# A two-layer graph network on one core: another order of work in the node stages between and after the layers

### What does this kernel compute?

```python
h = silu(edge_scalars @ Wfc1 * c);  w = h @ Wfc2 * c          # weights of each edge, 192 of them
f = lin(x, Wl1) * a                                           # node table, gathered by edge_src
msg = products(w, f[edge_src], edge_sh)                       # scalars 96, vectors 96 x 3
agg = segment_sum(msg, edge_dst, n)                           # layer 0: divided by the count
# layer 0
x = layernorm(x + lin(x, Wsc) * a + (agg_s @ Wa * a) * (lin(agg, Wl2) * a))
# layer 1, on the x of layer 0
angle = 0.1 * (agg_s @ W3) * a / sqrt(96)
x = layernorm(x + cos(angle) * lin(x, W_sc) * a + sin(angle) * lin(agg, W2) * a)

def layernorm(x):  return (x - mean(x)) / sqrt(var(x) + 1e-5)
```

### Which lines change?

Between the layers TensorE runs `conv_products` of two groups ahead, the second of them behind the transposes of a group and ahead of its table products; ScalarE normalises a group ahead of writing out the table tiles of the group before it; ahead of the last transposes stand two filling products instead of three. In both stages the inverse deviation takes four VectorE instructions instead of five, and the offset one as before. Behind the second layer the deviations of groups 1 and 2, and of 3 and 4, are taken together, the factors come one or two groups of sums later, ScalarE makes a square root of a constant behind the sines, VectorE normalises the first two tiles of the last group, and the last group is stored in two halves. `node_sums` is the former `node_group` up to the variance. In `angles` one instruction is gone behind the cosine factors; those lines and the new semaphore are left out here.

```diff
+BATCHES = (tuple((j,) for j in range(NG)), ((0,), (1, 2), (3, 4), (5,), (6,)))
...
+def batches_before(l, j):
+    return sum(b[-1] < NG * l + j for b in (*BATCHES[0], *(tuple(NG + i for i in b) for b in BATCHES[1])))
+
+def columns(l, batch):
+    t = [i for j in batch for i in tiles_of(ORDER[j])]
+    return slice(t[0], t[-1] + 1)
...
             layer_loads(1)
             n_out = 0
             for j, g in enumerate(ORDER):
+                t = tiles_of(g)
+                if j == NG - 1:
+                    sp.wait_ge(s_x1v, 1)
+                    sp.dma_start(out_v[:, t[0]:t[2], :], XY[:, t[0]:t[2], :]).then_inc(s_out, 16)
+                    sp.wait_ge(s_x1, NG + j + 1)
+                    sp.dma_start(out_v[:, t[2]:t[-1] + 1, :], XY[:, t[2]:t[-1] + 1, :]).then_inc(s_out, 16)
+                    n_out += 2
+                    continue
                 sp.wait_ge(s_x1, NG + j + 1)
-                t = tiles_of(g)
                 if t[-1] < NT - 1:
                     sp.dma_start(out_v[:, t[0]:t[-1] + 1, :], XY[:, t[0]:t[-1] + 1, :]).then_inc(s_out, 16)
                     n_out += 1
...
+            def deviation(l, batch):
+                c = columns(l, batch)
+                act.wait_ge(s_var, NG * l + batch[-1] + 1)
                 act.activation(dev[:, c], var[:, c], ACT.Sqrt).then_inc(s_sqrt, 1)
-            def normed(l, j):
-                act.wait_ge(s_inv, NG * l + j + 1)
-                for i in tiles_of(ORDER[j]):
+            def normed(l, j, tiles):
+                act.wait_ge(s_inv, batches_before(l, j) + 1)
+                for i in tiles:
                     ins = act.activation(XY[:, i, :], XY[:, i, :], ACT.Identity, scale=inv_dev[:, i:i + 1],
                                          bias=offset[:, i:i + 1])
...
             def between_layers():
                 for j in range(NG):
-                    deviation(0, j)
+                    deviation(0, (j,))
+                    normed(0, j, tiles_of(ORDER[j]))
                     if j > 0:
                         table_1(j - 1)
-                    normed(0, j)
                     columns_of(j)
                 table_1(NG - 1)
                 for j in range(NG):
...
                 act.wait_ge(s_reduced, 1)
                 act.activation(sin_r, rest, ACT.Sin)
                 act.activation(sin_half, rest, ACT.Sin, scale=0.5).then_inc(s_sin, 1)
+                act.activation(sig[0:CH, 0, 0:1], zero_col[:, :], ACT.Sqrt)
                 for j in range(3):
                     self_scaled(j)
-                for j in range(NG):
-                    deviation(1, j)
-                    if j + 3 < NG:
-                        self_scaled(j + 3)
-                    normed(1, j)
+                deviation(1, (0,))
+                self_scaled(3)
+                normed(1, 0, tiles_of(ORDER[0]))
+                self_scaled(4)
+                deviation(1, (1, 2))
+                self_scaled(5)
+                normed(1, 1, tiles_of(ORDER[1]))
+                normed(1, 2, tiles_of(ORDER[2]))
+                self_scaled(6)
+                deviation(1, (3, 4))
+                normed(1, 3, tiles_of(ORDER[3]))
+                normed(1, 4, tiles_of(ORDER[4]))
+                deviation(1, (5,))
+                deviation(1, (6,))
+                normed(1, 5, tiles_of(ORDER[5]))
+                normed(1, 6, tiles_of(ORDER[6])[2:])
...
-                vec.wait_ge(s_sqrt, NG * l + j + 1)
+            def node_factors(l, batch):
+                c, done = columns(l, batch), batches_before(l, batch[0])
+                mean = moments[:, c, 0:1].rearrange("p i o -> p (i o)")
+                vec.wait_ge(s_sqrt, done + 1)
                 vec.reciprocal(inv_a[:, c], dev[:, c]).then_inc(s_newton, 1)
-                vec.wait_ge(s_newton, n_c + 1)
-                vec.tensor_tensor(inv_b[:, c], inv_a[:, c], inv_a[:, c], ALU.mult).then_inc(s_newton, 1)
-                vec.wait_ge(s_newton, n_c + 2)
+                vec.wait_ge(s_newton, 4 * done + 1)
+                vec.scalar_tensor_tensor(out=inv_b[:, c], in0=inv_a[:, c], scalar=-0.5, in1=inv_a[:, c], op0=ALU.mult,
+                                         op1=ALU.mult).then_inc(s_newton, 1)
+                vec.wait_ge(s_newton, 4 * done + 2)
                 vec.tensor_tensor(inv_c[:, c], inv_b[:, c], var[:, c], ALU.mult).then_inc(s_newton, 1)
-                vec.wait_ge(s_newton, n_c + 3)
-                vec.tensor_scalar(inv_b[:, c], inv_c[:, c], -0.5, 1.5, ALU.mult, ALU.add).then_inc(s_newton, 1)
-                vec.wait_ge(s_newton, n_c + 4)
-                vec.tensor_tensor(inv_dev[:, c], inv_a[:, c], inv_b[:, c], ALU.mult).then_inc(s_newton, 1)
-                vec.wait_ge(s_newton, n_c + 5)
+                vec.wait_ge(s_newton, 4 * done + 3)
+                vec.scalar_tensor_tensor(out=inv_dev[:, c], in0=inv_c[:, c], scalar=1.5, in1=inv_a[:, c], op0=ALU.add,
+                                         op1=ALU.mult).then_inc(s_newton, 1)
+                vec.wait_ge(s_newton, 4 * done + 4)
                 vec.scalar_tensor_tensor(out=offset[:, c], in0=mean, scalar=-1.0, in1=inv_dev[:, c],
                                          op0=ALU.mult, op1=ALU.mult).then_inc(s_inv, 1)
+            def last_normed():
+                vec.wait_ge(s_inv, batches_before(1, NG))
+                for i in tiles_of(ORDER[NG - 1])[:2]:
+                    ins = vec.tensor_scalar(XY[:, i, :], XY[:, i, :], inv_dev[:, i:i + 1], offset[:, i:i + 1],
+                                            ALU.mult, ALU.add)
+                ins.then_inc(s_x1v, 1)
+            def between_layers():
+                for j in range(NG):
+                    node_sums(0, j)
+                    node_factors(0, (j,))
+                self_rows()
+            def after_layers():
+                angles()
+                node_sums(1, 0)
+                node_sums(1, 1)
+                node_factors(1, (0,))
+                node_sums(1, 2)
+                node_sums(1, 3)
+                node_factors(1, (1, 2))
+                node_sums(1, 4)
+                node_sums(1, 5)
+                node_factors(1, (3, 4))
+                node_sums(1, 6)
+                node_factors(1, (5,))
+                node_factors(1, (6,))
+                last_normed()
...
             def between_layers():
                 pe.wait_ge(s_wready, 6)
                 conv_products(0, 0)
+                conv_products(0, 1)
                 for j in range(NG):
-                    if j + 1 < NG:
-                        conv_products(0, j + 1)
                     if j == NG - 1:
                         pe.wait_ge(s_v, NG - 1)
-                        junk_products(3, 3)
+                        junk_products(2, 3)
                     transposes(j)
-                    if j == NG - 1:
+                    if j + 2 < NG:
+                        conv_products(0, j + 2)
+                    elif j == NG - 1:
                         junk_products(1, 3)
                     pe.wait_ge(s_xT, j + 1)
                     if j > 0:
```

More of the change, by code:

```diff
@@ L227, in gnn @@
         s_x1 = sem("s_x1")
+        s_x1v = sem("s_x1v")
         s_f1 = sem("s_f1")
@@ L718, in edge_steps, with node_sums @@
                         add_further(l, s - 1, 1 - k, base[q])
-            def node_group(l, j):
+            def node_sums(l, j):
                 t = tiles_of(ORDER[j])
@@ L723, in node_group @@
                 c = slice(t[0], t[-1] + 1)
-                n_a, n_b, n_c = (NG * l + j) * 4, NG * j, (NG * l + j) * 5
                 vec.wait_ge(s_conv, NG * l + j + 1)
@@ L763, in node_group @@
                 vec.tensor_scalar(var[:, c], square, 1e-5, None, ALU.add).then_inc(s_var, 1)
-                vec.wait_ge(s_var, NG * l + j + 1)
-                vec.wait_ge(s_sqrt, NG * l + j + 1)
+            def node_factors(l, batch):
+                c, done = columns(l, batch), batches_before(l, batch[0])
+                mean = moments[:, c, 0:1].rearrange("p i o -> p (i o)")
+                vec.wait_ge(s_sqrt, done + 1)
                 vec.reciprocal(inv_a[:, c], dev[:, c]).then_inc(s_newton, 1)
-                vec.wait_ge(s_newton, n_c + 1)
@@ L807, in angles @@
                 then(vec.tensor_tensor(sign_b, sign_a, sign_a, ALU.mult))
-                then(vec.tensor_scalar(sign, sign_b, -2.0, 1.0, ALU.mult, ALU.add))
+                then(vec.tensor_scalar(sign, sign_b, 4.0, -2.0, ALU.mult, ALU.add))
+                then(vec.scalar_tensor_tensor(out=sign_b, in0=sign, scalar=-0.5, in1=a_conv[:, :], op0=ALU.mult,
+                                              op1=ALU.mult))
                 vec.wait_ge(s_sin, 1)
                 then(vec.tensor_tensor(sign_a, sin_half, sin_half, ALU.mult))
-                then(vec.tensor_scalar(sign_a, sign_a, -2.0, 1.0, ALU.mult, ALU.add))
-                then(vec.tensor_tensor(c_self[:, :], sign_a, sign, ALU.mult))
```

(9 more changed lines are left out.)

### What did one profiled run look like?

The page is one execution under the profiler, slowest core; times in us unless marked ns, Lnnn a source line. Parts: engine busy times, 40 slices in busy tenths (PEclk is TensorE's granted clock), DMA queues, the critical chain, the costliest instruction groups (busy, mean ns, idle before and its releaser), DMA issues.

```text
span 2125.7 us, 57020 instructions
## 1 busy us (share of the span) xinstructions
PE 1905.8 (90%) x17407; PEld 1612.4 (76%) x17408; DVE 1677.3 (79%) x4502; ACT 1487.0 (70%) x5259; POOL 1510.9 (71%) x1593
## 2 busy tenths in 40 slices
PE   9999899899898898988889989889899899898896
PEld 7787777777787777777777777777777777777776
DVE  5788888888888888887658888888888888888875
ACT  3687777777777777776457777777777777777764
POOL 4677777777777777777247777777777777777761
PEclk6999999999999999999999999999999999999998
DMA  6233333333333333333123333333333333333321
GB/s 185 70 76 75 74 73 76 73 74 75 74 73 74 75 74 73 75 73 74 26 63 77 73 76 73 74 74 75 73 75 74 74 73 76 73 74 74 74 65 39
DMA packets 162759, 158.02 MB, mean 74 GB/s; under 512 B 85699, under 2 KB 136312, under 8 KB 162714
## 3 DMA queue, kind: packets, MB, share of 16 engines
q0 software_dynamic: 75264, 128.55, 25.2%
q1 hardware_dynamic: 83914, 26.36, 5.2%
q10 hardware_dynamic: 3536, 2.52, 0.4%
HBM read 151.19 MB, written 6.10 MB: 74 GB/s over the span
## 4 chain that ended last, share of the span: by engine, by line
DVE 22%; issue 21%; POOL 18%; PE 17%; DMA 16%; ACT 3%; DVEq 2%; POOLq 1%; ACTq 0%; SPq 0%
POOL e_src L364 18%; DMA e_src<-ftab,idx 16%; PE PS L883 9%; DVE msg L702 3%; DVE hot L604 3%; DVE t L675 3%; PE PS L875 3%; DVE p L699 2%; DVE msg L709 2%; DVE hT L659 2%; PE PS L866 2%; DVE msg L701 1%; DVE msg L706 1%; PE PS L933 1%; ACT e_sh L409 1%
## 5 line engine op out<-in xcount | busy, mean ns | idle before, releaser
L364 POOL DMA_INDIRECT e_src<-ftab,idx x1568 | 1483.1, 946 | 515.7 <-issue 471.9
L883 PEld LDWEIGHTS PS<-hot,msg 128*97 128x97 f32 x12544 | 1136.8, 169 | 300.4 <-issue 174.1
L883 PE MATMUL PS<-hot,msg 128*97 128x97 f32 x12544 | 1196.7, 254 | 157.2 <-ACT msg L416 82.1
L416 ACT ACTIVATE msg<-p,sh 128x64 f32<-128x64 f32 x3136 | 790.7, 335 | 407.2 <-DVE p L699 406.9
L409 ACT ACTIVATE e_sh<-e_src,sh 128x160 f32<-128x160 f32 x1568 | 539.7, 416 | 6.5 <-DMA e_src<-ftab,idx 1.0
L667 DVE TENSOR_TENSOR em<-e_src,PS 128x384 f32<-128x384 f32 x392 | 217.0, 554 | 280.3 <-DMA e_src<-ftab,idx 279.2
L875 PE MATMUL PS<-w_sb,hT 64*128 64x192 f32 x3136 | 368.2, 352 | 33.5 <-DVE hT L659 17.1
L875 PEld LDWEIGHTS PS<-w_sb,hT 64*128 64x128 f32 x3136 | 251.9, 188 | 78.6 <-DVE hT L659 32.5
L866 PE MATMUL PS<-es,w_sb 32*128 32x256 f32 x784 | 276.8, 433 | 1.2 <-DVE XY L566 0.7
L393 ACT ACTIVATE sig<-PS 128x256 f32<-128x256 f32 x392 | 144.8, 369 | 145.5 <-PE PS L866 145.4
L675 DVE TENSOR_REDUCE t<-em 128x128 f32<-128x384 f32 x392 | 229.7, 586 | 0.0
(11 more groups left out here) (108 smaller groups left out, 429.7 us busy)
## 6 DMA issues: line engine op xcount, KB each, us to landing
e_src<-ftab,idx POOLq DMA_INDIRECT x1568
es<-es_t SPq DMA_DIRECT2D x196, 64.0 KB
idx<-src_t SPq DMA_DIRECT2D x196, 4.0 KB
sh<-sh_t SPq DMA_DIRECT2D x196, 16.0 KB
ftab<-FT ACTq DMA_DIRECT2D x6, 320.0 KB, 5.0
XY<-x_nodes SPq DMA_DIRECT2D x6, 320.0 KB, 7.6
ftab<-FT SPq DMA_DIRECT2D x6, 320.0 KB, 2.5
nodes_out<-XY SPq DMA_DIRECT2D x6, 320.0 KB
```

Of the source, the lines that this page charges most:

```text
L364: pool.indirect_dma_start(out=e_src[:, q, u, :], out_offset=None, in_=ftab, in_offset=bass.IndirectOffsetOnAxis(ap=idx[:, half, k:k + 1], ...
L416: ins = act.activation(msg[:, k, u, 1 + m, 0:S0], p1[:, k, u, :], ACT.Copy, scale=sh[:, half, k * U + u, 1 + m:2 + m])
L883: ins = pe.matmul(s_ps(k)[:, c, 0:width], msg[:, k, u, c, :], onehot[:, u, :], start=(u == 0), stop=(u == U - 1))
```

### How long did it take before?

| what | value |
|---|---|
| time, median of 3 runs | 2123.62 us (2123.5 to 2124.89) |
| the profiled execution | 2127.61 us, span 2125.7 us |
| busy share of the span | TensorE 90%, weight loads 76%, VectorE 79%, GpSimd 71%, ScalarE 70% |
| mean granted TensorE clock | 0.971 |
| stage between the layers | from about 1026 to 1090 us of the span |
| stage behind the second layer | from about 2080 to 2125.7 us of the span |

### Did it help?

Run time stayed within half a per cent, down by 0.42%.

The changed kernel takes 2115.61 us (median of 6 runs, 2112.79 to 2117.23) against 2123.57 us before; the ratio is 0.9958, with an interval of 0.9947 to 0.9969, that is 8.9 us less (6.6 to 11.3).

The account below looks back on a forecast made before the run. TensorE was taken to set the pace between the layers, VectorE behind the second layer. Gains of about 5.5 us and 4.3 us sum to 9.8 us, giving 2114.0 us, range 2111 to 2119 us.

Parts of the forecast that it names:

- the end of the path: Between the layers, from the last sums through root, factors and normalisation: length kept, less one small instruction of about 0.2 us.
- sums placed behind the transposes cover ScalarE's copies: Between the layers, TensorE's idle time during ScalarE's copies of the transposes is filled in four groups, 4 x 0.91 us.
- the last group's sums come out from behind a set of table products: Between the layers, the last group's sums no longer stand behind a group's table products, 1.72 us.
- ScalarE's table tiles fit beside the sums: Between the layers, ScalarE's table tiles, now behind the normalisation, should still fit beside the sums; no size of its own.
- The contrary case: Denser order and shorter filling drop TensorE's clock over some 50 us, costing 17 us, ending at 2131 us; slower: chance 0.04.
- the sum: Behind the second layer, all terms of that stage together gain about 4.3 us.
- The table load of 1.28 us leaves the chain because it moves ahead into ScalarE's wait: Behind the second layer, the 1.28 us table load moves ahead into ScalarE's wait for the cosines.
- VectorE runs sums and factors without a break but for 0.8 us: Behind the second layer, VectorE's sums and factors end nearly 5 us earlier, with some 0.8 us waiting for ScalarE.
- six groups of sums: Behind the second layer, VectorE's sums up to the variance: 2.92 us a group, 17.5 us for six groups.
- the five batches of factors: Behind the second layer, VectorE's factors come in five batches at about 1.0 us each.
- 0.5 us had been taken off for the stores: At the end of the kernel, 0.5 us less gain because the last stores follow one another closely.
- The gain as one sum of waits and small instructions: Behind the second layer, root waits, small instructions and table load counted together, for about 4.3 us.

### Why was the prediction right in sum and wrong in a part?

**The main cause.** The change made the kernel 8.9 us faster (ratio 0.9958, 0.9947 to 0.9969), and the larger part comes from the order between the layers: TensorE makes sums of a later group where it stood idle while ScalarE copied a group's transposes, and a group of four tiles takes 6.38 instead of 7.45 us. With the whole order between the layers put back and the rest left as changed, the kernel was only 3.2 us faster than before (ratio 0.9985, 0.9975 to 0.9996), so the order is worth about 5.7 us by the times; by the two intervals this estimate holds to within some 3 us. By the traces it is 5.5 to 5.6 us: from the transposes of the first four-tile group to those of the last 37.2 us fell to 31.3 us, and some 0.3 us of that belong to the shorter chain of small VectorE instructions. The stage as a whole lost only 4.75 us in the two profiles, since its first sums ran at a lower clock after the change. The rest is 4.17 us in the stage behind the second layer, where 45.79 us fell to 41.62 us.

**Between the layers: right, but for the end of the path.** The prediction reckoned that sums placed behind the transposes cover ScalarE's copies in four groups (4 x 0.91 us) and that the last group's sums come out from behind a set of table products (1.72 us), and gave the stage 5.5 us. A group became 1.07 us shorter, the last group's sums ended 5.9 us earlier, counted from the first four-tile group's transposes, and the stretch lost 5.9 us. The 0.2 us by which the path behind these sums was to become shorter did not come (7.17 us before, 7.20 us after): TensorE's filling products now end 0.35 us behind the last normalisation. The step that ScalarE's table tiles fit beside the sums once the normalisation stands ahead of them held where there were sums, and it turned out to be a condition of the gain: with ScalarE's old order and TensorE's new one the kernel took 2140.19 us, 0.7% more than before. There the normalisation waited for products that stand directly ahead of its own transposes, and TensorE idled for 2.97 us in each of four groups.

**The contrary case, a lower clock, came true in small.** The prediction named a fall of the granted clock over some 50 us, from the denser order and the shorter filling, as the way to a slower kernel. In the changed kernel's profile the clock fell to 0.52 for 3.5 us, and the way to the first transposes became 1.4 us longer. In each of four runs that kept the new order between the layers, the first group took 9.66 instead of about 6.4 us. The new order is not needed for this: with the old order put back, the first group took 10.78 instead of 7.67 us, with the clock at 0.50 for 6 us of it. Whether the kernel before has the same fall in its timed executions isn't known from its one profile; what brings the fall remains open, and with it 1 to 3 us of the gain.

**Behind the second layer: the sum right, by luck in part.** The prediction gave this stage 4.3 us, and it measured 4.17 us. In detail, taken from VectorE's first instruction on the angles; "factors" are the inverse deviation and the offset of a group:

| stretch | before, us | after, us |
|---|---|---|
| to the sums of the first four-tile group | 9.09 | 6.87 |
| from there to the last factors | 26.16 | 23.97 |
| from the last factors to the end | 4.66 | 4.90 |

Three steps stand apart.

- *The table load of 1.28 us leaves the chain because it moves ahead into ScalarE's wait.* This step failed: the load left the chain, but the early root of a constant, which moves it, was not needed for that. With the early root alone left out, the sums of the first four-tile group began as early as with it (12.77 us against 12.75 us into the stage): with the first factors put behind the next sums, the first root had slack enough for the load. That run's stage was still 1.05 us longer, because a GpSimd addition then fell on one more VectorE instruction (1.22 us instead of 0.17 us). And with the old order of factors, the early root made the stage 1.21 us longer, not shorter. Each of these differences comes from one trace of each kernel.
- *VectorE runs sums and factors without a break but for 0.8 us.* The 0.8 us, VectorE waiting for ScalarE to finish two groups ahead of the next root, measured 0.73 us. What the sum lacked is a term: GpSimd adds the self terms to the same nodes at the same time, and some small VectorE instructions that meet such an addition last until it ends. In the old order the instruction that adds 1e-5 to the variance of four columns fell between the additions and took 0.17 us; the new order moved three of them into additions. With the additions of the last three groups left out, the stage was 1.68 us shorter and all seven variance instructions took 0.167 us on average, 0.404 us with them. That the sum came out right in spite of this is luck: six groups of sums took 2.82 us each where nothing collided, not 2.92 us (0.6 us less in all); the five batches of factors took 4.5 us, not 5.0 us; and the end became 0.24 us longer, where 0.5 us had been taken off for the stores.
- *The gain as one sum of waits and small instructions.* The prediction didn't price the new order and the smaller parts apart, so it doesn't say which of them carries the gain. With the old order and without the early root, the shorter inverse deviation and the halved last group alone gave 2.88 us of the 4.17 us: six groups of 4.09 instead of 4.34 us, and an end 1.05 us shorter behind the last factors. The new order and the early root together add 1.29 us, after 1.68 us given to the collisions. These 1.29 us rest on the traces: that kernel's only execution took 2114.57 us, no longer than the changed kernel's (2112.79 to 2117.23 us). In the new order the halved last group doesn't shorten the end, since ScalarE is still at the group before (4.90 us against 4.66 us before).

The Trainium skill bears on this in "SBUF — State Buffer", section "SBUF: two separate sides": GpSimd and VectorE share a pair of SBUF ports under an exclusive lock, which a VectorE instruction needs in a two-port mode, or with two inputs in SBUF against a GpSimd instruction that reads SBUF, and whoever comes second waits for the whole instruction of the other. The traces agree for two inputs: a `tensor_tensor` and a `scalar_tensor_tensor` on one column, both inputs in SBUF, took 1.45 and 1.53 us beside additions of 1.5 us, while instructions with two inputs in SBUF took 0.15 to 0.17 us between the layers beside GpSimd's clearing of `acc`, which only writes. The sums, which read one input from PSUM, took 1.26 us for four tiles beside additions and without them, and a reciprocal with one input on one column took 0.16 us while an addition was running. The variance instruction has one input: on four columns it was held, on one column it took 0.15 us in the middle of an addition. Whether a two-port mode makes this difference no run here shows.

### What carries over to other kernels?

Where TensorE waits for another engine to copy its output, put independent products of a later group between; but look first at what the other engine's list has ahead of the result that TensorE will want next, because moving TensorE's list alone made this kernel slower (2140.19 us, 0.7% more than before). When a serial chain is opened up so that engines overlap more, go through what the third engine does in the gaps: instructions that used to fall between GpSimd's additions may fall into them. And a wait that a change hides once can't be credited again to a second part of the same change.

### What did the runs show of the hardware that was not expected?

- VectorE instructions of 0.16 to 0.17 us took 0.52 to 1.53 us beside GpSimd additions of 1.54 us, each up to the end of an addition; with the additions gone, the variance instructions among them took 0.17 us. Not every small instruction was held: a variance instruction on one column took 0.15 us, and a reciprocal on one column 0.16 us, in the middle of additions.
- With only ScalarE's order put back, TensorE waited 2.97 us in each of four groups, and the granted clock was 0.63 to 0.74 over most of 37 us; in the kernel before, with waits of 0.9 us in each group, it was 1.00. The stretch from the first four-tile group's transposes to the last group's took 57.4 us there, where 44 us had been worked out for the full clock. The Trainium skill, "TensorE: Matmul & The Clock Gate", section "What's actually happening", says that the throttled state is the default and activity releases it. The trace agrees in part: the clock was low behind the long waits and rose again within each group's products, but in another run it fell to 0.50 for 6 us in a group whose wait was 0.9 us. That the long waits cause the low clock is likely, but no run here separates them from such falls.
